# Causal masking of the probabilities by GpSimd selects instead of TensorE mask products

## The chip, the core and the metric

The kernel runs on one core of a Trainium2 chip. The metric is the device time of one execution in microseconds (us), as a median over runs. Engines are called as the profile calls them: PE is TensorE (PEld its weight loads), DVE VectorE, ACT ScalarE, POOL GpSimd, SP the engine that issues most DMAs.

## The reference, cut to what matters

```
x = x + layernorm(attention(layernorm(x)))      # 32 batches of 512 tokens, 256 wide
x = x + layernorm(moe(layernorm(x)))            # 16 experts, 2 chosen per token, and a shared one

attention: q = rope(x Wq + bq), 16 heads of 16;  k, v = 4 groups, each used by 4 heads
    scores = q k^T / 4
    scores = where(causal, scores, -inf)        # key position <= query position
    out = softmax(scores) v Wo + bo
```

## The kernel before

**Turns.** The program runs in turns. Turn c holds the attention of batch c, and beside it earlier stages of batches c+1 to c+3 (layer norm, projections, row maxima) and later stages of batches c-1 and c-2 (output projection, second layer norm, routing, scatter to the expert lists). A turn has 44 slots (g, e): g is one of 4 key groups, e one of the 11 exponential units of the group. Slot order is the instruction order of all engines, each of which takes from it the steps that are its own. Each engine works strictly in this order and waits on semaphores for the others. What stands in a slot beside its exponential is written out by hand in tables: `MISC` (steps), `MAX_AT` (row-maximum units), `SIDE` (layer norm pieces, DMAs, splits). Turns 0 to 31 have exponentials. Behind them comes the expert phase, which has none.

**Attention of a batch.** q and k are split into three bf16 parts each, so that a bf16 product has nearly f32 precision. The parts are stored to DRAM and loaded back stacked (96 rows, `qs`, `ks`). Steps of a group g, with their names in the tables:

- M(g, u), six units: PE multiplies q by k into `ps_d` (two buffers), adds a mask product (`mask_max`, a very negative number above the diagonal), and DVE takes the row maximum. It runs one turn ahead for most groups.
- POOL splits the maxima of two groups into three parts (`split_max`); they become three more rows of `qs`.
- E(g, e): PE multiplies k by q, transposed, into `ps_a` (three buffers). Each product is followed by a mask product: `ident_bf` by `mask_exp`, 128x128, accumulated onto the diagonal block. ACT takes the exponential into `probs`, f32. There are 16 products and 16 mask products a group, 64 of each a turn.
- P(g, j), j the key tile: PE multiplies `probs` by v into `ps_out`; it waits until ACT has written that part of `probs`. ACT in turn waits, before it overwrites a part of `probs`, for the P of the group before (`weighed`).
- T(g): DVE transposes `ps_out` and takes reciprocals; W(g): POOL divides; R(pair): DVE transposes back; `op`: PE projects the output.

**Other steps that matter here.** `qe`, `kk`: PE projects q and k of batch c+2, DVE applies rope. `split0a/b/c`, `split1...`, `split2...` (q even, q odd, k): POOL adds the two rope halves into `rest` (a), casts `rest` to a bf16 part and subtracts it (b), and casts and subtracts again (c); each cast is a POOL tensor_tensor add of a zero column, six a turn. After split2c, SP stores the k parts (`store_k`), and in the next turn's slot (0, 5) waits for the stores and loads the stacks, which M(0, 0) needs. `root_proj`, `root_2`, `root_1`: POOL works out 1/sqrt of variances which DVE gathers (`moments_...`); the normalisations that use them (`norm_...`) run on ACT. `norm_1` feeds the transposes `xt` on PE. `cn` counts routed tokens (PE, then ten short DVE instructions ending in `slot`); POOL's scatter waits for them (its first instruction is the small add into `pool_cell`), then issues 8 indirect DMAs a turn.

Of the kernel before, what the change touches and what calls it, by code (L numbers as in the profile page):

```python
# [27 lines left out]
P = 128  # L28
# [54 lines left out]
    (3, 3): [("W", 1, 0), ("ht", 0, -1)],
    (3, 4): [("ht", 1, -1)],
    (3, 5): [("rg", 0, -1), ("mt", 0, 1)],
    (3, 6): [("vt", 0, 2), ("T", 2, 0)],
    (3, 7): [("rt", 0, -1)],
    (3, 10): [("W", 2, 0)],
}

MAX_AT = [[0, 0, 0, 3, 6, 10], [2, 3, 4, 5, 9, 9], [0, 3, 4, 5, 6, 7], [1, 2, 4, 6, 7, 9]]
# [4 lines left out]
    "load_x_res": (0, 6),  # L96
    "load_x": (0, 2),
    "store_q0": (2, 4),
    "store_h2": (3, 6),
    "store_q1": (3, 7),  # L100
    "store_k": (3, 8),
# [7 lines left out]
    "split0a": (1, 5),
    "split0b": (1, 9),  # L110
    "split0c": (2, 1),
    "split1a": (2, 6),
    "split1b": (3, 8),
    "split1c": (3, 8),
    "split2a": (3, 8),
    "split2b": (3, 9),
    "split2c": (3, 9),
    "norm_proj_a": (1, 9),
    "norm_proj_b": (1, 9),
    "norm_2_a": (2, 10),  # L120
    "norm_2_b": (2, 10),
    "norm_1_a": (3, 8),
    "norm_1_b": (3, 8),
    "weigh_choice_a": (0, 1),
    "weigh_choice_b": (0, 3),
    "plan_ends": (0, 9),
# [9 lines left out]
    "moments_2": (2, 5),  # L136
    "stats_1_a": (3, 0),
    "stats_1_b": (3, 1),
    "moments_1": (3, 3),
    "choose": (3, 10),  # L140
# [61 lines left out]
P_NO = count_of(("P",))  # L202

# [102 lines left out]
def layer(nc, a, out):  # L306
    ctx = ExitStack()
    with ctx:
# [32 lines left out]
        mask_exp = sb("mask_exp", [P, P], BF16)  # L341
# [26 lines left out]
def programs(nc, a, out, v):  # L368
# [4 lines left out]
    (ident, ident_bf, mask_max, mask_exp, before, ones_bf, iota_e, token) = (  # L373
        v[n] for n in ("ident", "ident_bf", "mask_max", "mask_exp", "before", "ones_bf", "iota_e", "token"))
# [8 lines left out]
    with ctx:  # L383
# [86 lines left out]
        weighed = sem("weighed")  # L470
# [132 lines left out]
    def _(pool):  # L603
# [6 lines left out]
        pool.memset(mask_exp[:, :], 0.0).then_inc(consts, 1)  # L610
# [7 lines left out]
        pool.wait_ge(consts, 11)  # L618
        for m in (ident, ident_bf):
# [20 lines left out]
        def split(b, unit, stage):  # L640
# [104 lines left out]
        for c in TURNS:  # L745
            for at, step, arg, ahead in TURN:
# [11 lines left out]
                if (c, at) == (B - 1, (2, 5)):  # L758
                    prepare_experts()
# [1225 lines left out]
```

## Time and profile before

| | us |
|---|---|
| median of three runs | 2498.98 |
| the runs | 2498.68, 2498.98, 2515.66 |
| the profiled execution, of it its span | 2516.8, 2515.0 |
| busy over the span: PE, DVE, POOL, ACT | 2301.2, 1935.4, 1690.8, 1396.8 |

The busy time is a union of intervals on an engine. Matmuls overlap each other, so a PE that reads as busy may still have room. The profiled execution is as long as the longest of the three runs and 17.8 us above the median.

### The profile page before, as it was taken

How to read it: one execution, taken by the hardware profiler on the slowest of the kernel's cores; microseconds unless marked ns; L12 is line 12 of the kernel's file. 1: busy time of each engine (PE TensorE's matmuls, PEld its weight loads, DVE VectorE, ACT ScalarE, POOL GpSimd, SP SyncE). 2: the span in 40 equal slices, each digit the busy share in tenths (PEclk: the TensorE clock that was granted, in tenths of full speed). 3: DMA queues.
4: the chain of work that ended last, by engine and by line, in shares of the span. 5: the costliest groups of instructions: out<-in, count | busy, mean ns of one | idle time of the engine just before them, and what ended most of it. 6: DMA issues, size and time to landing. Idle time of an engine off the chain costs nothing.

```text
span 2515.0 us, 57940 instructions
## 1 busy us (share of the span) xinstructions
PE 2301.2 (91%) x17882; PEld 1475.2 (59%) x17882; DVE 1935.4 (77%) x5145; ACT 1396.8 (56%) x3208; POOL 1690.8 (67%) x2888
## 2 busy tenths in 40 slices
PE   4899999999999999999999999998779889999997
PEld 2455555555555555555555555554658777777754
DVE  5788888888888888888988888875455444677778
ACT  1465666656666566665656656654435444444444
POOL 2557777677776777766767677744657555777776
PEclk7899999999999999999999999999899999999999
DMA  4446455565455644555444454342345455788877
GB/s 119 135 129 180 151 145 151 160 182 153 144 160 158 183 143 138 155 154 164 124 127 133 143 163 122 119 120 81 112 133 157 131 173 178 250 279 276 268 258 247
DMA packets 306382, 408.54 MB, mean 162 GB/s; under 512 B 28512, under 2 KB 254816, under 8 KB 305952
## 3 DMA queue, kind: packets, MB, share of 16 engines
q1 hardware_dynamic: 280064, 333.49, 45.0%
q0 software_dynamic: 26016, 71.34, 7.7%
q8 instruction: 151, 2.47, 0.4%
q14 instruction: 151, 1.24, 0.2%
HBM read 203.62 MB, written 182.75 MB: 154 GB/s over the span
## 4 chain that ended last, share of the span: by engine, by line
PE 50%; POOL 23%; DVE 9%; issue 8%; DMA 4%; ACT 3%; another core or an unknown queue 2%; SPq 1%; POOLq 0%; ACTq 0%; DVEq 0%
PE bank L1636 9%; PE ps_a L814 5%; PE ps_out L828 5%; PE ps_d L798 5%; PE bank L1650 5%; PE ps_d L844 4%; POOL q_parts L656 4%; PE ps_d L851 4%; DVE roped_q L1077 3%; POOL sorted_dram L727 3%; POOL rest L658 2%; PE bank L1617 2%; POOL guess L696 2%; POOL q_parts L658 2%
## 5 line engine op out<-in xcount | busy, mean ns | idle before, releaser
L941 ACT ACTIVATE probs<-ps_a 128x512 f32<-128x512 f32 (+1 forms) x1408 | 713.1, 558 | 444.9 <-PE ps_a L816 352.6
L1065 DVE TENSOR_REDUCE negmax<-ps_d 128x2 f32<-128x768 f32 (+3 forms) x768 | 773.2, 1032 | 151.3 <-PE ps_d L800 85.9
L814 PE MATMUL ps_a<-qs,ks 99*128 99x512 bf16 (+3 forms) x2048 | 516.2, 303 | 18.4 <-ACT probs L941 14.7
L798 PE MATMUL ps_d<-ks,qs 96*128 96x128 bf16 (+3 forms) x2048 | 489.2, 305 | 43.6 <-DMA qs<-q_stack_dram 26.6
L800 PE MATMUL ps_d<-mask_max,ident_bf 128*128 128x128 bf16 x2048 | 395.5, 222 | 0.0
L816 PE MATMUL ps_a<-mask_exp,ident_bf 128*128 128x128 bf16 x2048 | 388.5, 220 | 0.0
L1547 POOL DMA_INDIRECT y_dram<-ysb,to_row x286 | 286.7, 1002 | 90.7 <-issue 44.0
L828 PE MATMUL ps_out<-probs,va 128*32 128x512 f32 (+3 forms) x4096 | 332.8, 443 | 4.1 <-DVE by_token L1108 4.1
L798 PEld LDWEIGHTS ps_d<-ks,qs 96*128 96x128 bf16 x2048 | 202.8, 99 | 214.1 <-DVE negmax L1065 42.6
L814 PEld LDWEIGHTS ps_a<-qs,ks 99*128 99x128 bf16 x2048 | 199.6, 98 | 201.4 <-issue 64.4
L727 POOL DMA_INDIRECT sorted_dram<-h,slot x256 | 268.0, 1047 | 66.3 <-issue 65.1
L1636 PE MATMUL bank<-wgu,rows_t 128*128 x1144 | 301.7, 387 | 0.0
L1851 DVE TENSOR_TENSOR hid<-bank,gate 128x128 f32<-128x128 f32 x286 | 82.7, 289 | 240.7 <-ACT gate L1757 212.5
L816 PEld LDWEIGHTS ps_a<-mask_exp,ident_bf 128*128 128x128 bf16 x2048 | 201.7, 98 | 24.6 <-issue 19.9
L1650 PE MATMUL bank<-wd,hid_t 128*128 x572 | 178.1, 393 | 38.7 <-ACT hid_t L1763 31.4
L1636 PEld LDWEIGHTS bank<-wgu,rows_t 128*128 128x128 f32 x1144 | 198.3, 193 | 17.7 <-issue 0.4
L800 PEld LDWEIGHTS ps_d<-mask_max,ident_bf 128*128 128x128 bf16 x2048 | 203.2, 99 | 0.4 <-issue 0.3
L252 POOL TENSOR_TENSOR pool_cell<-zero_col 1x1 f32<-1x1 f32 x318 | 59.7, 188 | 202.6 <-DVE slot L1204 105.3
L828 PEld LDWEIGHTS ps_out<-probs,va 128*32 128x32 f32 x4096 | 107.9, 110 | 145.9 <-issue 86.1
L1757 ACT ACTIVATE gate<-bank 128x128 f32<-128x128 f32 x286 | 80.1, 280 | 157.4 <-PE bank L1636 101.6
L844 PE MATMUL ps_d<-h1t,wq 128*128 128x512 f32 x256 | 127.9, 627 | 43.2 <-DVE negmax L1065 42.3
L738 POOL TENSOR_TENSOR heads<-by_token,inverse 128x256 f32<-128x256 f32 x128 | 81.0, 632 | 114.2 <-DVE inverse L1110 114.0
(206 smaller groups left out, 4245.6 us busy)
## 6 DMA issues: line engine op xcount, KB each, us to landing
qs<-q_stack_dram SPq DMA_DIRECT2D x128, 384.0 KB
rows<-sorted_dram SPq DMA_DIRECT2D x286, 129.0 KB
y_in<-y_dram SPq DMA_DIRECT2D x32, 1024.0 KB
q_stack_dram<-q_parts SPq DMA_DIRECT2D x64, 384.0 KB, 2.8
x_in<-in_x SPq DMA_DIRECT2D x32, 512.0 KB
q_stack_dram<-q_parts SPq DMA_DIRECT2D x64, 256.0 KB, 3.0
x<-in_x SPq DMA_DIRECT2D x32, 512.0 KB
h_dram<-h SPq DMA_DIRECT2D x32, 512.0 KB
```

Of the source, the lines that this page charges most:

```text
L727: pool.indirect_dma_start(out=sorted_dram[b // SPLIT_AT][:, :], in_=h2[:, k, j, :], in_offset=None, out_offset=bass.IndirectOffsetOnAxis(a ...
L798: pe.matmul(ps_d[:, number % 2, at:at + width], qs[0:KR, b % 2, h, j * P:(j + 1) * P], ks[0:KR, b % 2, g, 0:width], start=True, stop=False)
L800: ins = pe.matmul(ps_d[:, number % 2, at + j * P:at + (j + 1) * P], ident_bf[:, :], mask_max[:, :], start=False, stop=True)
L814: pe.matmul(ps_a[:, number % 3, at:at + width], ks[0:KM, b % 2, g, j * P:(j + 1) * P], qs[0:KM, b % 2, g * HG + h0 + k, j * P:T], start=Tr ...
L816: ins = pe.matmul(ps_a[:, number % 3, at:at + P], ident_bf[:, :], mask_exp[:, :], start=False, stop=True)
L828: ins = pe.matmul(ps_out[32 * h:32 * h + 32, j * P:T], va[:, b % 3, j, g * 32:(g + 1) * 32], probs[:, at:at + width], start=(j == 0), stop ...
L844: ins = pe.matmul(ps, wq[:, c, arg, :] if step == "qe" else wkv[:, c, :], h1t[:, c, :], start=(c == 0), stop=(c == NC - 1))
L941: act.activation(probs[:, at:at + nh * width], ps_a[:, number % 3, 0:nh * width], ACT.Exp) \
L1065: dve.tensor_reduce(negmax[:, g // 2, j, at:at + nh], src, AX_X, ALU.max, negate=True) \
L1547: pool.indirect_dma_start(out=y_dram[:, :], in_=ysb[:, k, :], in_offset=None, out_offset=bass.IndirectOffsetOnAxis(ap=to_row[k][:, 0:1].bi ...
L1636: ins = pe.matmul(ps_gu[t % 2][:, 0:2 * I], rows_t[:, t % 2, c, :], wgu[:, expert[t], c, :], start=(c == 0), stop=(c == NC - 1))
L1650: pe.matmul(ps_y[t % 2][:, 0:D], hid_t[:, t % 2, :], wd[:, expert[t], :], start=True, stop=True) \
```

## The change

The mask product of E is dropped, and with it `mask_exp`; ACT takes the exponential of unmasked scores above the diagonal too. A new step Z (`triangle`), 16 a turn, is one POOL affine_select in place over the diagonal blocks of the four heads of one (g, j): 128 partitions by 4 x 128 f32, everything above the diagonal becomes 0. It waits for the last exponential of its (g, j), and P now waits for it (`triangled`) in place of ACT. The six casts of the splits move from POOL to ACT (`cast`), so a split goes POOL, ACT, POOL, ACT, POOL. All three tables get new slots.

```diff
-        mask_exp = sb("mask_exp", [P, P], BF16)
 MISC = {
+    (0, 3): [("Z", 15, -1), ("Z", 14, -1)],
...
-    (3, 10): [("W", 2, 0)],
+    (3, 10): [("Z", 13, 0), ("W", 2, 0)],
 SIDE = {
...
-    "root_1": (3, 9),
+    "root_1": (3, 5),
...
+    "cast2c": (3, 10),
 def split(b, unit, stage):
...
-                steps.did(pool.tensor_tensor(parts[k], r, zero_col[0:n, :].to_broadcast([n, T]), ALU.add))
-                steps.settle()
                 steps.did(pool.tensor_tensor(parts[2] if k == 1 else r, r, parts[k], ALU.subtract))
+        def triangle(b, g, j):
+            pool.wait_ge(a_taken, A_NO["E", (g, LAST_OF_J[j]), b] + 1)
+            width = T - j * P
+            own = probs[:, PROBS_AT[j]:PROBS_AT[j] + HG * width].rearrange("p (h w) -> p h w", h=HG)[:, :, 0:P]
+            pool.affine_select(out=own, in_=own, compare_op=ALU.is_ge, fill=0.0, base=0,
+                               pattern=[[0, HG], [1, P]], channel_multiplier=-1).then_inc(triangled, 1)
 def score_exp(b, g, u):
...
-                pe.matmul(ps_a[:, number % 3, at:at + width], ks[0:KM, b % 2, g, j * P:(j + 1) * P],
-                          qs[0:KM, b % 2, g * HG + h0 + k, j * P:T], start=True, stop=False)
-                ins = pe.matmul(ps_a[:, number % 3, at:at + P], ident_bf[:, :], mask_exp[:, :],
-                                start=False, stop=True)
+                ins = pe.matmul(ps_a[:, number % 3, at:at + width], ks[0:KM, b % 2, g, j * P:(j + 1) * P],
+                                qs[0:KM, b % 2, g * HG + h0 + k, j * P:T], start=True, stop=True)
 def weigh(b, g, j):
-            pe.wait_ge(a_taken, A_NO["E", (g, LAST_OF_J[j]), b] + 1)
+            pe.wait_ge(triangled, Z_NO["Z", HG * g + j, b] + 1)
+        def cast(b, unit, k):
+            n = G * DH if unit == 2 else P
+            part = k_parts[:, k, :] if unit == 2 else q_parts[:, unit, k, :]
+            if unit == 0 and k == 0 and b >= 1:
+                act.wait_ge(parts_stored[(b - 1) % 2], PER_STORE * ((b - 1) // 2 + 1))
+            act.wait_ge(split_steps, SPLITS * (3 * b + unit) + 2 * k + 1)
+            act.copy(part, rest[0:n, :]).then_inc(split_steps, 1)
```

The first place is POOL around the turn's boundary. Before, from the k casts and subtractions (split2b, split2c) to the scatter (`pool_cell`, then the DMAs):

```order
L656 TENSOR_TENSOR k_parts_negmax_t<-rest,zero_col 64x512 [waits split_steps,ln_ready0]
L658 TENSOR_TENSOR rest<-rest,k_parts_negmax_t 64x512 [waits split_steps]
L656 TENSOR_TENSOR k_parts_negmax_t<-rest,zero_col 64x512 [waits split_steps]
L658 TENSOR_TENSOR k_parts_negmax_t<-rest,k_parts_negmax_t 64x512 [waits split_steps]
L738 TENSOR_TENSOR heads<-by_token,inverse 128x16x16 [waits headst_ready,inverse_ready] x2
L252 TENSOR_TENSOR pool_cell<-zero_col 1x1 [waits paused,h2_copied,slots_ready]
L727 DMA sorted_dram<-h,slot 166016x258 x2
```

The same place now, on POOL, from Z12 and split2a on (the selects are Z12, Z13, Z15, Z14 with Z0, Z1 with Z2):

```order
L680 AFFINE_SELECT probs<-probs 128x4x128 [waits a_taken]
L673 TENSOR_TENSOR rest<-roped_k_v_t 64x512 [waits split_steps,d_taken]
L680 AFFINE_SELECT probs<-probs 128x4x128 [waits a_taken]
L755 TENSOR_TENSOR heads<-by_token,inverse 128x16x16 [waits headst_ready,inverse_ready]
L667 TENSOR_TENSOR rest<-rest,k_parts_negmax_t 64x512 [waits split_steps]
L667 TENSOR_TENSOR k_parts_negmax_t<-rest,k_parts_negmax_t 64x512 [waits split_steps]
L680 AFFINE_SELECT probs<-probs 128x512 [waits a_taken]
L680 AFFINE_SELECT probs<-probs 128x4x128 [waits a_taken] x2
L755 TENSOR_TENSOR heads<-by_token,inverse 128x16x16 [waits headst_ready,inverse_ready]
L680 AFFINE_SELECT probs<-probs 128x4x128 [waits a_taken] x2
L268 TENSOR_TENSOR pool_cell<-zero_col 1x1 [waits paused,h2_copied,slots_ready]
L744 DMA sorted_dram<-h,slot 166016x258 x4
```

The casts are gone, selects stand on both sides of the subtractions and of W(3), and four DMAs of the scatter in place of two follow each other.

The second place is ACT around the same boundary. Before, from the exponential in slot (3, 10) over `norm_1` to the first slots of the next turn:

```order
L961 ACTIVATE gates<-gates,act_bias 128x64 [waits a_taken]
L941 ACTIVATE probs<-ps_a 128x512 [waits weighed,a_full]
L986 ACTIVATE h<-x_in,shift,rstd 128x256 [waits ln_ready0]
L986 ACTIVATE h<-x_in,shift,rstd 128x256 x3
L941 ACTIVATE probs<-ps_a 128x512 [waits weighed,a_full] x6
```

The same place now, on ACT:

```order
L958 ACTIVATE probs<-ps_a 128x512 [waits weighed,a_full] x2
L998 CAST k_parts_negmax_t<-rest 64x512 [waits split_steps]
L1012 ACTIVATE h<-x_in,shift,rstd 128x256 [waits ln_ready0]
L1012 ACTIVATE h<-x_in,shift,rstd 128x256
L958 ACTIVATE probs<-ps_a 128x512 [waits weighed,a_full]
L998 CAST k_parts_negmax_t<-rest 64x512 [waits split_steps]
L1012 ACTIVATE h<-x_in,shift,rstd 128x256 x2
L958 ACTIVATE probs<-ps_a 128x512 [waits weighed,a_full] x4
```

`norm_1` is cut in two halves, and a cast that waits for a POOL subtraction or addition stands ahead of each half.

## Rows read from the trace of the kernel before

**Rows 1.** Three stretches: length; busy us of PE, PEld, DVE, ACT, POOL; then clock.

```profile
137.72:1498.80 1361.08, 1299.36 (x11936) 774.32 (x11935) 1190.91 (x2790) 860.18 (x1759) 973.46 (x1629) 1.00 0.51 151
800.35:852.47 52.12, 49.99 (x462) 29.70 (x460) 45.54 (x107) 33.28 (x69) 37.72 (x64) 1.00 0.54 158
1700.00:2515.00 815.00, 718.84 (x3526) 535.02 (x3523) 488.65 (x1845) 366.93 (x1109) 536.75 (x937) 0.97 0.61 196
```

**Rows 2.** Groups by line and shape: busy us, mean ns of one, idle before.

```profile
L816 PE MATMUL ps_a<-mask_exp,ident_bf 128*128 128x128 bf16 x2048 | 388.5, 220 | 0.0
...
L972 ACT COPY h2t<-ps_a 128x512 f32<-128x512 f32 x64 | 37.6, 588 | 1.7 <-PE ps_a L880 0.6 <-issue 0.4
```

**Rows 3.** PE in order of time, one turn: start, duration.

```profile
809.06 0.86 PE L828 MATMUL ps_out<-probs,va 128*32 128x256 f32 x16
...
815.51 0.22 PE L816 MATMUL ps_a<-mask_exp,ident_bf 128*128 128x128 bf16 x1
815.57 0.38 PE L814 MATMUL ps_a<-qs,ks 99*128 99x512 bf16 x1
...
819.81 0.23 PE L798 MATMUL ps_d<-ks,qs 96*128 96x128 bf16 x1
```

**Rows 4.** POOL in order of time, the same turn; in brackets the idle time before.

```profile
807.69 1.15 POOL L658 TENSOR_TENSOR k_parts_negmax_t<-rest,k_parts_negmax_t 64x512 bf16<-64x512 f32 x1
...
812.18 0.62 POOL L738 TENSOR_TENSOR heads<-by_token,inverse 128x256 f32<-128x256 f32 x1 [2.76 <-DVE inverse L1110]
816.13 0.18 POOL L252 TENSOR_TENSOR pool_cell<-zero_col 1x1 f32<-1x1 f32 x1 [3.33 <-DVE slot L1204]
...
827.88 0.20 POOL L694 TENSOR_TENSOR var<-moments,eps 128x4 f32<-128x4 f32 x1 [2.81 <-DVE moments L1046]
...
835.43 1.05 POOL L656 TENSOR_TENSOR q_parts<-rest,zero_col 128x512 bf16<-128x512 f32 x1
836.57 1.16 POOL L658 TENSOR_TENSOR rest<-rest,q_parts 128x512 f32<-128x512 f32 x1
...
859.81 1.15 POOL L658 TENSOR_TENSOR k_parts_negmax_t<-rest,k_parts_negmax_t 64x512 bf16<-64x512 f32 x1
```

**Rows 5.** SP's queue in order of time, the same turn.

```profile
808.87 1.94 SPq L525 DMA_DIRECT2D k_stack_dram<-k_parts_negmax_t  x3
...
813.32 0.33 SPq L534 DMA_DIRECT2D ks<-k_stack_dram  x1
```

**Rows 6.** DVE in order of time, the same turn.

```profile
813.72 0.13 DVE L1181 COPY counts<-counts 128x16 f32<-128x16 f32 x1
...
815.89 0.17 DVE L1204 SCALAR_TENSOR_TENSOR slot<-expert,routed_pos 128x8 uint32<-128x8 f32 x1
...
817.83 0.69 DVE L1091 TENSOR_TENSOR proj<-ps_d,bo 128x512 f32<-128x512 f32 x1 [0.64 <-PE ps_d L851]
819.55 0.69 DVE L1091 TENSOR_TENSOR proj<-ps_d,bo 128x512 f32<-128x512 f32 x1 [1.03 <-PE ps_d L851]
...
826.53 0.96 DVE L1065 TENSOR_REDUCE negmax<-ps_d 128x2 f32<-128x768 f32 x1 [2.05 <-PE ps_d L844]
```

**Rows 7.** ACT in order of time, the same turn.

```profile
804.19 2.07 ACT L986 ACTIVATE h<-x_in,shift,rstd 128x256 f32<-128x256 f32 x4 [2.24 <-POOL shift L714]
806.17 3.76 ACT L941 ACTIVATE probs<-ps_a 128x512 f32<-128x512 f32 x8
```

**Rows 8.** POOL's first microseconds, the constants; the last row is from the groups.

```profile
1.43 0.21 POOL L612 MEMSET ones_bf<- 128x128 bf16 x1
1.57 0.10 POOL L613 MEMSET zero_col<- 128x1 f32 x1
...
2.61 0.29 POOL L623 TENSOR_SCALAR_AFFINE_SELECT mask_max<-mask_max 128x128 bf16<-128x128 bf16 x1
2.86 0.28 POOL L626 TENSOR_SCALAR_AFFINE_SELECT mask_exp<-mask_exp 128x128 bf16<-128x128 bf16 x1
...
L1539 POOL IOTA own_row<- 128x512 f32 x1 | 0.6, 567 | 0.0
```

More of the change, by code:

```diff
@@ L95 @@
     "load_stacks": (0, 5),
[L96 to L101, printed above, removed]
+    "load_x_res": (0, 4),
+    "load_x": (0, 5),
+    "store_q0": (2, 9),
+    "store_h2": (3, 3),
+    "store_q1": (3, 9),
+    "store_k": (3, 10),
     "scatter0": (0, 9),
-    "scatter1": (0, 10),
-    "scatter2": (0, 10),
+    "scatter1": (0, 9),
+    "scatter2": (1, 0),
     "scatter3": (1, 8),
     "root_proj": (1, 2),
-    "root_2": (2, 5),
-    "root_1": (3, 9),
[L109 to L120, printed above, removed]
-    "norm_2_b": (2, 10),
[L122 to L126, printed above, removed]
+    "root_2": (2, 4),
+    "root_1": (3, 5),
+    "split0a": (1, 6),
+    "split0b": (1, 10),
+    "split0c": (2, 3),
+    "split1a": (2, 5),
+    "split1b": (3, 3),
+    "split1c": (3, 6),
+    "split2a": (3, 9),
+    "split2b": (3, 10),
+    "split2c": (3, 10),
+    "norm_proj_a": (1, 8),
+    "norm_proj_b": (1, 8),
+    "norm_2_a": (2, 8),
+    "norm_2_b": (2, 10),
+    "norm_1_a": (3, 9),
+    "norm_1_b": (3, 10),
+    "weigh_choice_a": (0, 0),
+    "weigh_choice_b": (0, 2),
+    "plan_ends": (0, 10),
     "plan_tiles": (1, 0),
-    "plan_limits": (1, 7),
-    "stats_proj_a": (1, 2),
-    "stats_proj_b": (1, 4),
+    "plan_limits": (1, 8),
+    "stats_proj_a": (1, 0),
+    "stats_proj_b": (1, 1),
     "moments_proj": (1, 5),
-    "add_residual_a": (1, 9),
+    "add_residual_a": (1, 10),
     "add_residual_b": (1, 10),
@@ L135 @@
     "stats_2_b": (2, 0),
[L136 to L140, printed above, removed]
+    "moments_2": (2, 1),
+    "stats_1_a": (2, 6),
+    "stats_1_b": (2, 10),
+    "moments_1": (3, 0),
+    "choose": (3, 7),
+    "cast0b": (1, 9),
+    "cast0c": (2, 1),
+    "cast1b": (2, 9),
+    "cast1c": (3, 3),
+    "cast2b": (3, 9),
+    "cast2c": (3, 10),
 }
@@ L372, in programs @@
         v[n] for n in ("wq", "wkv", "bq", "bk", "rope", "wo", "bo", "gate_w", "act_bias", "wgu", "wd"))
[L373 to L374 removed]
+    (ident, ident_bf, mask_max, before, ones_bf, iota_e, token) = (
+        v[n] for n in ("ident", "ident_bf", "mask_max", "before", "ones_bf", "iota_e", "token"))
     (h2_std, h2_mean, counts, pool_cell, dve_cell, zero_col, tile_no, row_no) = (
@@ L751, in _ @@
                     divide(b, arg)
+                if step == "Z" and exists(b):
+                    triangle(b, arg // HG, arg % HG)
                 if step != "side":
@@ L999, in _ @@
                         double_weights(c - 1)
+                    if exists(c + 2) and c + 2 > 0:
+                        for unit in range(3):
+                            for k in range(2):
+                                if at == SIDE[f"cast{unit}" + "bc"[k]]:
+                                    cast(c + 2, unit, k)
                     for part in range(2):
```

33 lines of the change are left out of this document (8 added, 25 removed), and 23 rows, old and new, of the table MISC.

## The prediction

> **What bounds the kernel now.** I read the stretches first. From 137.72 to 1498.80 us PE is busy 95% of the time, DVE 87%, POOL 72%, ACT 63%; after 1700 us no exponential is left and the change has nothing to act on [rows 1]. So the place is the 32 turns of the first part. The same POOL instruction, the end of split2c, stands at 807.69 and at 859.81 [rows 4], so a turn takes 52.1 us. In that turn DVE is busy 45.5, POOL 37.7, ACT 33.3 us [rows 1].
>
> The timelines then say that PE's 50.0 us are not what closes the turn. A loop does, and it runs through POOL. (1) split2c ends at 808.84, SP stores the parts at once, loads the stacks from 813.32, and M(0, 0) starts on PE at 819.81 [rows 3 to 5]: 11.0 us. (2) From there maxima, statistics and a DVE wait of 2.05 us for a q projection that PE had put between them [rows 6] lead to `root_proj` on POOL at 827.88: 8.1 us. (3) From 827.88 POOL works without a wait longer than 0.2 us up to the next split2c, which ends at 860.96: 33.1 us [rows 4]. 11.0 + 8.1 + 33.1 is 52.2, the turn. A second path closes beside it: ACT waits 2.24 us for `root_1` before it can normalise [rows 7], and holds up exponentials meanwhile. POOL itself idles at three waits, 2.76, 3.33 and 2.81 us [rows 4], with 0.2 us elsewhere 9.1 in all, so its row of work with the gaps of its own is 43.0 us a turn.
>
> **What is removed from PE.** The groups give 388.5 us to the 2048 mask products, 220 ns each [rows 2], and that is the number not to use: the next matmul starts 0.06 us after one of them [rows 3], the rest is overlap. 64 x 0.06 = 3.8 us a turn, 123 us in all, and only as far as PE ends last, which it does in parts of the loop alone. PE falls to some 46 us by the modelled row.
>
> **What is added to POOL: the price of a select.** No row has one of 512 elements in four runs. From below: an iota of 512 columns, which only writes, took 0.57 us [rows 8]. From above: a select of 128 columns took 0.29 us and the next began 0.25 us later; four in a row would be 1.0 us. Between them: a memset grows from 0.10 to 0.21 us from 1 to 128 columns, 0.82 ns a column [rows 8]; 0.29 + 384 x 0.00082 = 0.61 us. I take 0.61, near the iota, because the iota row confirms the slope at the right length. 16 selects are 9.8 us a turn, between 9.1 and 16.
>
> **What leaves POOL.** Six casts, 1.05 us each with 0.09 to the next instruction [rows 4]: 6.8 us. POOL's row of work: 43.0 - 6.8 + 9.8 = 46.0 us. Two waits come with the new order whatever the others do. split2c follows split2b directly and has to wait for ACT's cast between them, one copy (0.59 us [rows 2]) and two handovers: 0.9 us. And W(3) comes after Z15, Z14 and Z0, but needs P(3, 2) and P(3, 3) (0.86 us [rows 3]) and DVE's transpose and reciprocal (about 1 us) after Z15 and Z14; Z0 covers 0.6 of it, and the scatter behind waits for `cn`: some 2 us. So POOL cannot turn in less than 46.0 + 0.9 + 2.0 = 48.9 us.
>
> **What is added to ACT.** Six casts at 0.5 to 0.6 us are 3 us on 33.3 busy of 52, which is free as work. As a wait it is not. A cast stands in ACT's row in front of exponentials, and waits for POOL. At the turn's boundary cast2c waits for split2b, and behind it are queued the second half of `norm_1`, then the exponentials of group 0; PE runs at most three `ps_a` buffers ahead of these, and `xt` needs `norm_1`. That makes a new loop. From the end of split2b: cast with handovers 0.8, two normalisations 1.05 (half of 2.07 [rows 7]), four exponentials 2.0 (0.47 to 0.5 each [rows 7]) until PE has a free buffer ahead of P(3, 2), then 0.2, P 0.86, transpose and reciprocal 0.96, the `cn` chain on DVE 2.35 (from 813.72 to 816.06 [rows 6]), handover 0.1: 8.3 us to the scatter's first instruction. From that to the next end of split2b POOL does all of its 46.0 us but Z15, Z14, Z0, Z1, Z2, W(3) and split2c: 41.1 us. Together 49.4 us.
>
> **What moves.** The stack loop becomes 11.0 + 2.9 + 33.3 = 47.2 us: statistics now stand ahead of M(0, 0), so only two maxima and the moments follow it, and the 2.05 us wait goes; POOL's part loses 6.8 us of casts and gains nine selects (5.5), W(2) (0.6) and the wait for cast2c (0.9). `root_1` goes from behind the splits to slot (3, 5), which ends the old wait of 2.24 us on ACT; next there is the wait for cast2c, priced above. On SP the two 512 KB loads of x change places around the stack loads, and q stores come a few slots later; the stack loads still start when the k stores have landed, so I put that at nothing; it would cost one issue, half a microsecond, if x_res came late. DVE loses nothing: 45.5 us and waits of 6.6 now. Of these the two at the output projection, 0.64 and 1.03 us [rows 6], stay, since PE's f32 products there keep their length, and some at q and k: about 48.5 us. PE's idle share stays small beside these, and its clock is granted in full in the turns [rows 1], so I put no clock loss into the sum. Constants, first turns and the expert phase: nothing.
>
> **Sum.** Four bounds on a turn: the new loop 49.4, POOL's row 48.9, DVE 48.5, the stack loop 47.2. They are close together, so some of their waits will add; I take 50.0, 0.6 above the longest. 52.1 - 50.0 = 2.1 us, times 32 is 67 us. The profiled execution of 2516.8 us would be 2450; it lies 17.8 us above the median of 2498.98, a difference that I have no row for, so I move the median: 2432 us.
>
> **Rivals.** *A dear select, POOL overflows: slower.* Strided runs of 128 columns may each pay what a separate select pays. POOL's row is 36.2 without selects, plus 2.9 of waits, plus 16 times the price: it passes 52.9 us, 1% slower, from 0.86 us on. At 1.0 us it is 55.1 us, +96 us: 2595. For it: the upper bound rests on the only selects in the trace. Against it: the iota and memset slopes. 16%.
>
> *The gain is eaten: no change.* At a price of 0.75 to 0.85 us the same formula gives 51.1 to 52.7 us a turn, 2467 to 2518. The same comes about at 0.61 if ACT's six waits for POOL hold up exponentials in the middle of the turn too (cast0b stands four slots behind split0a, which itself stands behind `root_proj`). 24%, about 2487. The Trainium skill (GPSIMD Engine Reference, "3.1 Elementwise — side-by-side cycle accounting") gives 769 ns for 512 elements in its best loop, and advises VectorE over GpSimd for elementwise work; no row here has that length with a read. By that price the row would be an estimate of 51.4 us and the gain some 20 us.
>
> *The waits overlap well, DVE sets the turn: faster still.* With the bound at DVE's 45.5 us and the output projection's waits alone, a turn is 47.5 us, -147 us: 2352. For it: PE now has room in every turn. Against it: POOL's 48.9. 16%.
>
> *PE was the bound after all:* then 3.8 us a turn come off, 2376, between the forecast and the case before; PE's 95% speaks for it, DVE's and POOL's bounds above 48 us against it. It is within the faster cases.
>
> **Chances.** Forecast 44%, its own range 2400 to 2465; with the faster rivals 60% for faster by over 1%; 24% within 1%, which is about what a measurement of this kernel can tell from no change; 16% slower. The range runs from DVE's bound, 2350, to a select of about 0.87 us, 2525.
>
> **What would show it.** In the profile after: selects of about 0.6 us; POOL the busiest row but DVE, some 41 us busy of a turn of 50; the turn's length from the same instruction in two turns; an ACT wait on POOL ahead of cast2c; POOL waits before W(3) and the scatter, hardly any elsewhere; M(0, 0) no longer at the end of the chain; PE busy well under 95%. It is wrong if a select is over 0.75 us, if PE waits for selects ahead of P in the middle of the turn, or if its clock drops.

## The result, and the profile after

| | before | after |
|---|---|---|
| median of ten runs each, us | 2502.09 | 2481.29 |
| ratio, 95% interval | 1 | 0.9907 [0.9876, 0.9937] |
| profiled execution, its span | 2516.8, 2515.0 | 2485.5, 2483.8 |
| mean granted clock of PE | 0.98 | 0.961 |

The kernel became faster by 0.9%, 21 us, where 67 were forecast. The span lost 31.2 us, and the instruction that begins a turn's scatter (the small add into `pool_cell`) shows where. It first stands at 188.58 before and at 177.23 after: 11.3 us are won ahead of it. Twenty-eight turns later it stands at 1654.38 and 1633.75: 9.3 us are won in 28 turns. The last 10.6 us are won behind that. So these 28 turns, out of the 32 from which 67 us were to come, gave 0.33 us each, from a mean of 52.35 to 52.02.

The stretches show why (length; busy us of PE, PEld, DVE, ACT, POOL; clock), first those 28 turns before:

```profile
188.58:1654.38 1465.80, 1398.78 (x12848) 833.45 (x12847) 1279.57 (x2993) 923.04 (x1887) 1054.31 (x1757) 1.00 0.51 150
```

and after: the 28 turns, two turns that follow each other, and three pieces of another turn:

```profile
177.23:1633.75 1456.52, 1346.54 (x11065) 737.94 (x11057) 1316.55 (x2993) 996.67 (x2053) 1161.21 (x2036) 0.97 0.51 151
279.52:330.04 50.52, 46.68 (x401) 25.84 (x395) 46.77 (x107) 35.91 (x74) 41.51 (x73) 1.00 0.56 166
330.04:382.04 52.00, 48.03 (x402) 26.34 (x395) 46.83 (x107) 35.91 (x75) 41.70 (x74) 0.97 0.54 159
...
660.00:662.00 2.00, 0.00 (x0) 0.00 (x0) 1.97 (x7) 1.48 (x4) 2.00 (x3) 1.00 0.00 0
662.00:664.00 2.00, 1.88 (x21) 0.96 (x21) 2.00 (x8) 0.49 (x1) 1.64 (x4) 0.75 0.42 140
664.00:666.00 2.00, 2.00 (x14) 1.05 (x9) 1.10 (x2) 0.45 (x1) 1.49 (x9) 0.50 0.75 253
```

A turn in which PE keeps its clock takes 50.2 to 50.8 us, and there are 5 of them in the 28; the other 23 stand at 0.94 or 0.97 and most take 51.6 to 53.1, as long as a turn before [rows 1]. In the pieces PE does nothing for 2 us and then runs at 0.50 of its clock, the level of 1.2 GHz, for some 3 us. PE in order of time shows the wait, and a product of 512 columns at either level:

```profile
662.12 0.34 PE L817 MATMUL ps_d<-ks,qs 96*128 96x384 bf16 x1 [2.44 <-DVE negmax L1096]
...
665.84 0.63 PE L817 MATMUL ps_d<-ks,qs 96*128 96x512 bf16 x1
...
667.00 0.38 PE L817 MATMUL ps_d<-ks,qs 96*128 96x512 bf16 x1
```

It is M(1, 2), which waits for DVE to free a `ps_d`. 25 of the 28 turns have this wait, 2.23 us or longer, and in one more M(1, 5) waits 3.06 us; the two without such a wait keep their clock, and so, for a reason that stays open, do three that have it. DVE is late because of one step ahead of it, the residual add, two instructions of 128x512:

```profile
652.94 4.13 DVE L1096 TENSOR_REDUCE negmax<-ps_d 128x2 f32<-128x768 f32 x4
656.98 3.05 DVE L1084 TENSOR_TENSOR x<-proj,x 128x512 f32<-128x512 f32 x2
```

POOL at the same time:

```profile
656.36 0.96 POOL L744 DMA_INDIRECT sorted_dram<-h,slot  x1 [0.30 <-issue]
657.34 1.01 POOL L755 TENSOR_TENSOR heads<-by_token,inverse 128x256 f32<-128x256 f32 x1
658.32 1.15 POOL L667 TENSOR_TENSOR rest<-rest,q_parts 128x512 f32<-128x512 f32 x1
659.43 1.69 POOL L680 TENSOR_SCALAR_AFFINE_SELECT probs<-probs 128x512 f32<-128x512 f32 x2
```

In the kernel before, the same two adds took 1.28 us, and beside them POOL issued DMAs (POOL, then DVE):

```profile
676.32 1.09 POOL L727 DMA_INDIRECT sorted_dram<-h,slot  x1 [0.17 <-issue]
677.72 1.45 POOL L727 DMA_INDIRECT sorted_dram<-h,slot  x1 [0.30 <-issue]
```

```profile
677.05 1.28 DVE L1053 TENSOR_TENSOR x<-proj,x 128x512 f32<-128x512 f32 x2
```

Behind the DMAs POOL now has W(0), a subtraction and two selects without a gap, and DVE's adds stand in the middle of them. In the two turns that have no long wait of PE the adds took 1.28 us, as before. The division of W(0) took 1.01 us in place of 0.62 [rows 4].

DVE's waits, against [rows 6]: those at the output projection stayed, and the 2.05 us for a q projection became 0.43.

```profile
643.40 0.69 DVE L1122 TENSOR_TENSOR proj<-ps_d,bo 128x512 f32<-128x512 f32 x1 [0.95 <-issue]
645.12 0.69 DVE L1122 TENSOR_TENSOR proj<-ps_d,bo 128x512 f32<-128x512 f32 x1 [1.04 <-issue]
...
651.74 1.28 DVE L1108 SCALAR_TENSOR_TENSOR roped_q<-ps_d,bq,rope 128x1024 f32<-128x1024 f32 x1 [0.43 <-PE ps_d L861]
```

The groups after give the new operations (busy us, mean ns): a select 0.66 us (median 0.63), a cast on ACT 0.61 to 0.63.

```profile
L680 POOL TENSOR_SCALAR_AFFINE_SELECT probs<-probs 128x512 f32<-128x512 f32 x512 | 336.9, 664 | 78.1 <-ACT probs L958 68.7
...
L1084 DVE TENSOR_TENSOR x<-proj,x 128x512 f32<-128x512 f32 x64 | 88.4, 1420 | 4.9 <-ACT proj L1012 4.9
...
L998 ACT CAST q_parts<-rest 128x512 bf16<-128x512 f32 x124 | 77.5, 625 | 46.7 <-POOL rest L669 27.0 <-POOL rest L667 18.9
```

POOL at the boundary, which answers to [rows 4], has the two waits that the prediction named, 0.83 for `cast2c` and 2.20 ahead of W(3); the scatter's is 0.31 where it was 3.33:

```profile
683.55 1.15 POOL L667 TENSOR_TENSOR k_parts_negmax_t<-rest,k_parts_negmax_t 64x512 bf16<-64x512 f32 x1 [0.83 <-ACT k_parts_negmax_t L998]
...
689.38 0.62 POOL L755 TENSOR_TENSOR heads<-by_token,inverse 128x256 f32<-128x256 f32 x1 [2.20 <-DVE inverse L1141]
...
691.63 0.18 POOL L268 TENSOR_TENSOR pool_cell<-zero_col 1x1 f32<-1x1 f32 x1 [0.31 <-DVE slot L1235]
```

The chain that ended last, by engine, before and then after, says that the way through POOL is gone and DVE stands in its place:

```profile
PE 50%; POOL 23%; DVE 9%; issue 8%; DMA 4%; ACT 3%; another core or an unknown queue 2%; SPq 1%; POOLq 0%; ACTq 0%; DVEq 0%
```

```profile
PE 57%; DVE 25%; issue 6%; POOL 5%; ACT 2%; DMA 2%; another core or an unknown queue 2%; SPq 1%; ACTq 0%; DVEq 0%; POOLq 0%
```

### The profile page after: what moved, and what is told of

It is laid out like the page before. It is cut to its first block, busy times and chain, and to the rows that moved or that the text cites. A ratio compares the mean times of both kernels' runs of the same rounds, so it can differ in the third digit from the quotient of the medians.

```text
span 2483.8 us, 54414 instructions
## 1 busy us (share of the span) xinstructions
PE 2233.5 (90%) x15834; PEld 1365.3 (55%) x15834; DVE 1977.5 (80%) x5145; ACT 1479.9 (60%) x3394; POOL 1816.3 (73%) x3212
## 3 DMA queue, kind: packets, MB, share of 16 engines
q14 instruction: 156, 1.28, 0.2%
## 4 chain that ended last, share of the span: by engine, by line
PE 57%; DVE 25%; issue 6%; POOL 5%; ACT 2%; DMA 2%; another core or an unknown queue 2%; SPq 1%; ACTq 0%; DVEq 0%; POOLq 0%
DVE negmax L1096 12%; PE bank L1667 9%; PE ps_out L845 7%; PE ps_d L861 6%; PE ps_a L833 6%; PE ps_d L817 6%; PE bank L1681 5%; PE ps_d L868 4%; DVE x L1084 3%; PE ps_d L819 3%; PE bank L1648 2%; DVE roped_q L1108 2%; PE ps_a L897 2%; PE bank L1733 2%
## 5 line engine op out<-in xcount | busy, mean ns | idle before, releaser
L817 PE MATMUL ps_d<-ks,qs 96*128 96x128 bf16 (+3 forms) x2048 | 501.2, 312 | 106.5 <-DVE negmax L1096 82.1
L833 PE MATMUL ps_a<-qs,ks 99*128 99x512 bf16 (+3 forms) x2048 | 464.0, 308 | 19.8 <-ACT h1t L989 8.4
L680 POOL TENSOR_SCALAR_AFFINE_SELECT probs<-probs 128x512 f32<-128x512 f32 x512 | 336.9, 664 | 78.1 <-ACT probs L958 68.7
L845 PE MATMUL ps_out<-probs,va 128*32 128x512 f32 (+3 forms) x4096 | 344.9, 455 | 9.7 <-POOL probs L680 9.0
L744 POOL DMA_INDIRECT sorted_dram<-h,slot x256 | 256.7, 1003 | 67.7 <-issue 67.7
L833 PEld LDWEIGHTS ps_a<-qs,ks 99*128 99x128 bf16 x2048 | 167.5, 100 | 224.2 <-issue 108.2
L1794 ACT COPY hid_t<-bank 128x128 f32<-128x128 f32 x286 | 75.3, 263 | 145.4 <-PE bank L1675 120.8
L1902 DVE SCALAR_TENSOR_TENSOR ysb<-bank,rows 128x256 f32<-128x256 f32 x286 | 138.3, 483 | 6.8 <-remote 3.7
L755 POOL TENSOR_TENSOR heads<-by_token,inverse 128x256 f32<-128x256 f32 x128 | 88.7, 693 | 71.1 <-DVE inverse L1141 70.5
L1681 PEld LDWEIGHTS bank<-wd,hid_t 128*128 128x128 f32 x572 | 105.4, 192 | 61.6 <-issue 49.0
```

The costliest lines, as they stand in the source:

```text
L680: pool.affine_select(out=own, in_=own, compare_op=ALU.is_ge, fill=0.0, base=0, pattern=[[0, HG], [1, P]], channel_multiplier=-1).then_inc( ...
L744: pool.indirect_dma_start(out=sorted_dram[b // SPLIT_AT][:, :], in_=h2[:, k, j, :], in_offset=None, out_offset=bass.IndirectOffsetOnAxis(a ...
L817: pe.matmul(ps_d[:, number % 2, at:at + width], qs[0:KR, b % 2, h, j * P:(j + 1) * P], ks[0:KR, b % 2, g, 0:width], start=True, stop=False)
L833: ins = pe.matmul(ps_a[:, number % 3, at:at + width], ks[0:KM, b % 2, g, j * P:(j + 1) * P], qs[0:KM, b % 2, g * HG + h0 + k, j * P:T], st ...
L845: ins = pe.matmul(ps_out[32 * h:32 * h + 32, j * P:T], va[:, b % 3, j, g * 32:(g + 1) * 32], probs[:, at:at + width], start=(j == 0), stop ...
L1681: pe.matmul(ps_y[t % 2][:, 0:D], hid_t[:, t % 2, :], wd[:, expert[t], :], start=True, stop=True) \
```

## The experiments

The questions: is it the clock that ate the gain; what sets the turn when the clock is full; and why is DVE's add long. Ratios are to the kernel before, run on the same chip; its median lay between 2490 and 2509 us from chip to chip, so runs are compared by ratio and by turn, not by their times alone.

### Idle products while PE waits

Nine bf16 products of 512 columns, whose results nobody reads, ahead of PE's wait:

```diff
 def score_max(b, g, u):
+            if (g, u) == (1, 2):
+                for _ in range(9):
+                    pe.matmul(ps_d[:, number % 2, T:2 * T], ident_bf[:, :], ks[:, b % 2, g, :], start=True, stop=True)
             if number >= 2:
                 pe.wait_ge(d_taken, number - 1)
```

> Nine 128x512 bf16 products that nobody reads are put on PE ahead of the wait of M(1, 2), into the half of ps_d that unit M(1, 0) leaves unused. Theory A (clock): in the changed kernel PE waits 2.44 us there in every turn for DVE, and in most turns its clock then falls to 1.2 GHz for some 3 us; turns with a clock of 1.00 take 50.5 us, those with 0.97 take 52.0. The nine products take some 1.95 us of the same 2.44, so the clock stays, the turns come to 50.5 us and the kernel to about 2440 us (0.976 of before). Theory B (POOL's row sets the turn, the clock is a symptom): the PE wait is filled, turns stay at 52, 2481 us. Theory C (PE is the bound): 1.95 us a turn longer, 2540 us.

2439.92 us, ratio 0.9787 [0.9773, 0.9801]. 24 of 28 turns take 50.6 or 50.7 us at full clock, and the mean is 50.92 where the changed kernel has 52.02. One turn, then PE around the wait:

```profile
637.55:688.14 50.59, 48.65 (x411) 26.71 (x404) 46.84 (x107) 35.98 (x75) 41.62 (x74) 1.00 0.55 167
```

```profile
657.42 2.11 PE L814 MATMUL ps_d<-ks,ident_bf 128*128 128x512 bf16 x9
660.05 0.34 PE L820 MATMUL ps_d<-ks,qs 96*128 96x384 bf16 x1 [0.53 <-DVE negmax L1099]
```

Work that nobody reads, put into the wait, takes 1.1 us off a turn, as theory A had it. The lost clock was the cost, and this kernel beats both others. With four products in place of nine:

> The changed kernel with four idle products in place of nine ahead of M(1, 2), some 0.9 us of work in place of 1.9. If what counts is that PE does not stand idle for the whole wait, four give part of the gain: 2440 to 2465 us, with some turns at 0.97. If any work in the wait keeps the clock, it is the 2440 us of nine; if nine are needed, the 2481 us of none.

2443.88 us, 0.9809 [0.9793, 0.9825], turns of 50.5 at full clock: four do as well. By the Trainium skill (TensorE: Matmul & The Clock Gate, "Part 1: The HAM clock gate"), the lower clock is the state of rest, which activity lifts; these two runs agree.

### Selects and mask products, each alone

Mask products back and no selects (the new order and ACT's casts alone):

```diff
-                if step == "Z" and exists(b):
-                    triangle(b, arg // HG, arg % HG)
...
+                ins = pe.matmul(ps_a[:, number % 3, at:at + P], ident_bf[:, :], mask_exp[:, :],
+                                start=False, stop=True)
...
-            pe.wait_ge(triangled, Z_NO["Z", HG * g + j, b] + 1)
+            pe.wait_ge(a_taken, A_NO["E", (g, LAST_OF_J[j]), b] + 1)
```

> The mask products are back on PE, the selects are gone and P waits for ACT as before; what is left of the change is the casts on ACT and the new order. Theory B: POOL loses 10.6 us a turn, its row no longer bounds, turns of 47.5 to 48.5 us, 2350 to 2390 us. Theory A: POOL was not the bound; the turn is decided by DVE's residual add beside POOL, PE's wait behind it and PE's clock; turns of 50 to 52 us, 2430 to 2490 us. Theory C (PE): 3.8 us a turn more than the changed kernel, 2600 us.

2466.33 us, 0.9893 [0.9878, 0.9908]; turns 51.6 at full clock, some 53.0 below it, a mean of 51.91. That is theory A; B and C are out. It also says what the exchange itself was worth as it ran: with the mask products on PE as before, the new order and ACT's casts give as much (0.9893) as the changed kernel with its selects (0.9907, a mean turn of 52.02). No run separates the order from the casts. The selects stay and the mask products come back too:

> Both the mask products and the selects: the changed kernel with the PE work of before put back. Theory A: the 3.8 us of PE work a turn lie mostly in time in which PE waits or would run at half clock, so the turn is 51 to 52.5 us with the clock at 1.00, 2450 to 2500 us: little or nothing was gained by taking the products away. Theory B: unchanged, 2481. Theory C: 3.8 us a turn more, 2600 us.

2583.69 us, 1.0362 [1.0348, 1.0376], a mean turn of 55.67. Theory A missed: here the two adds took 4.96 us, and PE waited 3.76 us for DVE behind them. The time is near theory C's 2600, but PE's work does not make it by itself, since the same products without selects gave 51.91. Neither of them (the selects dropped as above), with every probability 1:

```diff
-            act.activation(probs[:, at:at + nh * width], ps_a[:, number % 3, 0:nh * width], ACT.Exp) \
+            act.activation(probs[:, at:at + nh * width], ps_a[:, number % 3, 0:nh * width], ACT.Exp, scale=0.0) \
```

> The changed kernel with neither selects nor mask products; exponentials with scale 0, so every probability is 1 and the causal mask is left out. If the select's 3.8 us and the mask products' 3.65 us a turn add up separately, the turn is some 48.3 us, about 120 us less than with either, 2345 to 2375 us. If the loops through POOL and DVE that the prediction named set the turn, it keeps 50 to 51 us and the time is 2430 to 2460 us. A granted clock of 1.00 throughout would say that the select is what lowers it.

2449.74 us, 0.9842 [0.9816, 0.9868]; turns of 49.9 at full clock and of 51.3 and 52.4 below it, so the clock falls without selects too. The costs do not add up: with mask products the selects lengthen the mean turn by 3.76 us (55.67 over 51.91), without them by 0.55 (52.02 over 51.47). With the nine idle products:

> The kernel with neither selects nor mask products (every probability is 1, the causal mask is left out), with the nine idle products ahead of M(1, 2) that gave the changed kernel its clock back. It gives the price of the 16 selects in a turn at a full clock. If DVE's row sets the turn once the clock is full, the turn is 49.9 us, that of this kernel's own undisturbed turns, 0.7 below the 50.6 with selects, 2410 to 2425 us. If POOL's row sets it, taking away 10.6 us of selects takes 2 us or more, 2380 us or less.

2417.48 us, 0.9700 [0.9687, 0.9714], as DVE's row, its busy time in a turn, would have it:

```profile
580.34:630.26 49.92, 48.51 (x408) 26.72 (x404) 46.25 (x107) 35.87 (x75) 31.52 (x57) 1.00 0.54 163
```

POOL has 10.1 us less to do than with selects, and the turn is 0.67 us shorter, about what DVE lost (0.59). At full clock POOL's row does not set the turn. Put side by side at full clock, a turn is 52.1 us before, 51.6 in the new order with mask products, 49.9 without them and 50.6 with the selects: the mask products were worth 1.6 us, and the selects cost 0.7 of them.

### The order of before without its mask products

The mask products of E dropped and nothing in their place, every probability 1:

```diff
...
-                ins = pe.matmul(ps_a[:, number % 3, at:at + P], ident_bf[:, :], mask_exp[:, :],
-                                start=False, stop=True)
...
```

> The kernel before in its own order, with E's mask products dropped and nothing put in their place; exponentials with scale 0, so every probability is 1 and the causal mask is left out. The prediction's reading, by which a loop through POOL closes the turn at 52.1 us whatever PE does: a turn loses 0 to 1.5 us, 2445 to 2495 us. The rival, that PE's work closed the turn: it loses 3.6 to 3.8 us, some 2375 us. If PE's new idle time lowers its clock, turns go down less, with a granted clock under 1.00.

2486.90 us, 0.9984 [0.9965, 1.0003]. Two turns:

```profile
596.85:648.30 51.45, 47.07 (x397) 25.76 (x396) 45.62 (x107) 33.13 (x69) 37.51 (x63) 1.00 0.55 164
648.30:701.42 53.12, 48.61 (x397) 26.98 (x396) 45.64 (x107) 33.38 (x70) 37.51 (x64) 0.97 0.57 164
```

At full clock a turn is 51.1 to 51.5, 0.6 to 1.0 less than before, though PE lost 2.8 us of busy time: PE did not close the old turn. Turns with a clock of 0.97 take 52.5 to 53.1 and give the gain back. So neither the selects nor the new order are needed for the loss: it comes with less work on PE. Of 28 turns, the clock falls in 2 before and in 5 in the new order with mask products, against 9 here and 21 in the new order with neither.

### Moving what stands beside the add

POOL's DMAs elsewhere:

```diff
-    "scatter3": (1, 8),
+    "scatter3": (1, 10),
-    "split0b": (1, 10),
+    "split0b": (2, 0),
-    "cast0c": (2, 1),
+    "cast0c": (2, 2),
```

> scatter3 goes from slot (1, 8) to (1, 10), split0b from (1, 10) to (2, 0), cast0c from (2, 1) to (2, 2), so that POOL issues two indirect DMAs while DVE adds the residual, instead of dividing heads and subtracting. Theory A: the residual add of 128x512 f32, 0.68 us each in the kernel before, takes 3.05 us for two in the changed one because a POOL tensor_tensor runs beside it; apart they take 1.3 to 1.5 us again, PE's wait at M(1, 2) falls from 2.44 to about 1 us, the clock stays, turns of 49.5 to 50.5 us, 2410 to 2440 us. Theory B: POOL has the same work, 2481 us.

2497.54 us, 1.0025 [1.001, 1.004], DVE 47.7 us a turn: missed. The adds, which came 0.9 us before the DMAs ended, ran into what POOL does behind them and took 3.84 us. Next, W(0) and scatter2 moved so that DMAs surround the add:

```diff
-    (1, 6): [("T", 0, 0), ("qe", 0, 2), ("qe", 1, 2)],
+    (1, 6): [("T", 0, 0), ("W", 0, 0), ("qe", 0, 2), ("qe", 1, 2)],
...
-    (1, 10): [("W", 0, 0)],
...
-    "scatter2": (1, 0),
+    "scatter2": (1, 8),
```

> The changed kernel with two of POOL's steps moved, so that POOL issues DMAs where DVE does the residual add ahead of M(1, 2): W(0) goes from slot (1, 10) to (1, 6), scatter2 from (1, 0) to (1, 8). Theory 'POOL holds up DVE's add, PE waits, its clock falls': the two adds take 1.3 to 1.6 us in place of 3.05, DVE falls to some 45.5 us a turn, PE's wait ahead of M(1, 2) from 2.43 to 1 us or less, the granted clock is 1.00 in every turn, turns are 49 to 50.5 us, the time 2400 to 2440 us. Rival 'the add is long for another reason': the two adds keep 3 us, the time is the 2481 us of the changed kernel. Second rival: the scatter, now later, is late for the steps behind it on POOL, the add is short and turns are still 52 us.

2482.60 us, 0.9972 [0.9951, 0.9993]. The adds took 1.28 us and DVE 45.25, as the theory had it, but the turn stayed at 51.8 to 53.1 with a clock of 0.94 to 0.97: PE waits 1.16 us for DVE and then 1.29 for ACT in the same place. The long add was not alone in making PE wait: with a short one PE, which has lost its mask products, still runs ahead there. With nine idle products as well:

> The changed kernel with both edits: POOL's two steps moved so that DMAs stand beside DVE's add, and nine idle 128x512 products ahead of M(1, 2) that keep PE at work while it waits. If the shorter add already keeps the clock, the nine products cost up to 3 us a turn, 2440 to 2500 us. If some wait of over 2 us stays, they keep the clock at 1.00 and the time is that of nine products alone, 2440 us, or up to 1 us a turn better, 2405 us.

2465.36 us, 0.9897 [0.9871, 0.9923]: full clock, turns of 51.6, behind the run with idle products alone. Moving scatter2 made another wait: DVE now stands 1.39 us for M's products. W(0) alone moved, ahead of scatter3, with nine idle products and without:

```diff
-    (1, 8): [("mt", 1, 0)],
-    (1, 10): [("W", 0, 0)],
+    (1, 8): [("mt", 1, 0), ("W", 0, 0)],
```

> The changed kernel with nine idle products, and with W(0) on POOL ahead of the two DMAs of scatter3 in place of behind them, so that these DMAs stand beside DVE's residual add and nothing is late for W(0). Theory 'POOL holds up the add, and with a full clock DVE's row sets the turn': the two adds take 1.3 to 2.0 us in place of 3.09, DVE 45.2 to 46, the turn loses as much as DVE, 49.3 to 50.2 us, 2400 to 2430 us. Rival 'DVE's row doesn't set it': the adds are short, the turn stays at 50.6 us, 2440 us.

> The same move of W(0), without the nine idle products. If the long add alone makes PE wait and lose its clock, a short add brings most turns to a granted clock of 1.00 and the time to 2440 us or less. If PE, which has lost its mask products, runs ahead of DVE in this stretch anyway, the add is short, PE waits some 1.5 us and the clock still falls: 2460 to 2480 us.

2502.69 us, 1.0037 [1.0023, 1.0050], and 2536.28 us, 1.0176 [1.0161, 1.0190]: both missed, and both say why. The adds begin with the second DMA and last 4.99 us; DVE first, then POOL, in the run with idle products:

```profile
675.81 4.99 DVE L1086 TENSOR_TENSOR x<-proj,x 128x512 f32<-128x512 f32 x2
```

```profile
675.79 0.96 POOL L743 DMA_INDIRECT sorted_dram<-h,slot  x1 [0.30 <-issue]
676.77 1.17 POOL L666 TENSOR_TENSOR rest<-rest,q_parts 128x512 f32<-128x512 f32 x1
677.88 1.24 POOL L679 TENSOR_SCALAR_AFFINE_SELECT probs<-probs 128x512 f32<-128x512 f32 x2
679.08 1.15 POOL L666 TENSOR_TENSOR q_parts<-rest,q_parts 128x512 bf16<-128x512 f32 x1
```

POOL's last instruction ends at 680.23, and the second add 0.57 us later, less than the 0.64 that one takes beside DMAs. It was held off until POOL paused. Next the add itself moved between two maxima, with four idle products:

```diff
-MAX_AT = [[1, 1, 2, 4, 9, 10], [3, 3, 8, 9, 9, 9], [1, 2, 4, 5, 6, 9], [1, 2, 4, 6, 7, 9]]
+MAX_AT = [[1, 1, 2, 4, 9, 10], [3, 3, 8, 8, 9, 9], [1, 2, 4, 5, 6, 9], [1, 2, 4, 6, 7, 9]]
-    "add_residual_a": (1, 10),
-    "add_residual_b": (1, 10),
+    "add_residual_a": (1, 8),
+    "add_residual_b": (1, 8),
```

> The changed kernel with four idle products; DVE's residual add moves ahead of the last two maxima of its group, to slot (1, 8), where POOL issues the DMAs of scatter3, and one maximum moves up by a slot to make room. POOL's order is untouched. Theory 'the add is held up by POOL's instructions and DVE's row sets the turn': the two adds take 1.3 to 1.7 us in place of 3.04, DVE 45.3 us, a wait of up to 0.5 us for ACT's normalisation comes in, the turn is 49.4 to 50.0 us in place of 50.5, 2405 to 2425 us. Rival: the add is short, but maxima that come earlier leave PE to wait elsewhere, the turn is 50.5 us or more, 2440 us or more.

2575.11 us, 1.0283 [1.0245, 1.0321]. Missed: DVE waits 2.01 us for ACT's normalisation in place of 0.5, and the adds then still meet POOL's run (3.33 us), in turns of 54.5. The last of these gives the add to POOL, with four idle products:

```diff
+        def add_residual(b):
+            pool.wait_ge(proj_normed, b + 1)
+            pool.wait_ge(x_res_loaded, 16 * (b + 1))
+            for part in range(2):
+                own = slice(2 * part, 2 * part + 2)
+                pool.tensor_tensor(x1[:, own, :], proj[:, own, :], x1[:, own, :], ALU.add).then_inc(x1_ready, 1)
...
-            dve.tensor_tensor(x1[:, own, :], proj[:, own, :], x1[:, own, :], ALU.add).then_inc(x1_ready, 1)
+            dve.wait_ge(x1_ready, 2 * b + part + 1)
```

> The changed kernel with four idle products; the residual add moves to POOL, whole, with W(0) ahead of it and the two DMAs of scatter3 behind. DVE loses 3.0 us of 46.8 and waits for POOL instead. POOL gains two adds of 1.27 us, 44 us busy a turn, and DVE can begin its statistics some 1 to 2 us sooner than now. If DVE's row sets the turn: 48.8 to 50.0 us, 2390 to 2425 us. If POOL's row takes over (44 us with 6 to 7 us of waits): 50.5 us or more, 2440 us or more.

2497.32 us, 0.9964 [0.9940, 0.9987]. DVE's row fell to 44.6 us, and the turn rose to 51.9: everything on POOL behind the two adds (2.51 us) is late, ACT waits 3.06 us for a subtraction, and PE for ACT.

### The add itself

Nine idle products, and the add cut to 4 of 256 columns, then the same without idle products:

```diff
-            dve.tensor_tensor(x1[:, own, :], proj[:, own, :], x1[:, own, :], ALU.add).then_inc(x1_ready, 1)
+            dve.tensor_tensor(x1[:, own, 0:4], proj[:, own, 0:4], x1[:, own, 0:4], ALU.add).then_inc(x1_ready, 1)
```

> The changed kernel with nine idle products, in which the residual add leaves out all but 4 of the 256 columns (the residual of the attention is left out). Theory 'with a full clock DVE's row sets the turn': DVE loses 2.9 us and so does the turn, 47.6 to 48.3 us, 2345 to 2370 us. Rival 'a loop through POOL sets it': the turn loses less than 1 us, 2410 us or more.

> The same without the residual add but for 4 of 256 columns, and without the idle products. If the add alone makes PE wait ahead of M(1, 2), that wait goes from 2.43 us to nothing, the granted clock is 1.00 and the time that of the run with idle products or less. If PE runs ahead of DVE there for lack of mask products, some 1 us of wait is left and the clock may still fall in some turns.

2438.32 us, 0.9742 [0.9711, 0.9773], and 2465.64 us, 0.9830 [0.9797, 0.9863], with turns of 51.3 at a clock of 0.97. Both expectations rest on an add that costs nothing. It still took 2.71 us, with eight elements a partition each (DVE, then the turn):

```profile
650.04 2.71 DVE L1087 TENSOR_TENSOR x<-proj,x 128x8 f32<-128x8 f32 x2
```

```profile
632.71:682.90 50.19, 48.58 (x409) 26.71 (x404) 46.45 (x107) 35.93 (x75) 40.66 (x73) 1.00 0.56 167
```

In the first of the 28 turns, where the adds were not held up, the two took 0.25 us. So what costs is the wait beside POOL, not the work. Then a form with one input in the add's place:

```diff
-            dve.tensor_tensor(x1[:, own, :], proj[:, own, :], x1[:, own, :], ALU.add).then_inc(x1_ready, 1)
+            dve.tensor_scalar(x1[:, own, :], proj[:, own, :], 1.0, None, ALU.mult).then_inc(x1_ready, 1)
```

> The changed kernel with nine idle products, in which DVE's residual add of two SBUF inputs becomes a multiplication of one by 1.0 into the same place (the residual of the attention is left out; size and place as before). Theory 'POOL holds up what takes two inputs from SBUF, and DVE's row sets the turn': the two instructions take 1.4 us or less in place of 3.09, DVE 45.2 us or less, the turn 48.6 to 49.3 us, 2380 to 2405 us. If any DVE instruction is held up in this place, they stay near 3 us and the turn at 50.6. If they are short and the turn stays above 50 us, DVE's row doesn't set it.

2440.09 us, 0.9730 [0.9688, 0.9773]. It was held up as well, 2.54 us for two, so the theory that it takes two inputs fell (DVE, then the turn):

```profile
698.99 2.54 DVE L1087 TENSOR_SCALAR x<-proj 128x512 f32<-128x512 f32 x2
```

```profile
631.66:681.67 50.01, 48.55 (x410) 26.71 (x404) 46.26 (x107) 35.96 (x75) 41.07 (x73) 1.00 0.56 168
```

The Trainium skill (SBUF — State Buffer, "Who interferes with whom") names both forms, two inputs in SBUF and a one-input form in a 2-port mode, as taking a port pair that GpSimd also needs, and says: "Issue order, not op shape, decides who blocks." The three runs agree in that the form made little difference (3.09, 2.71 and 2.54 us for two), and 2.71 us for eight elements is its blocking and not a slower transfer.

**What sets the turn at full clock.** In the changed kernel's order the turn follows DVE's busy time, one for one:

| kernel | DVE busy | turn | difference |
|---|---|---|---|
| neither, nine idle products | 46.25 | 49.92 | 3.67 |
| one input, nine idle products | 46.26 | 50.01 | 3.75 |
| 4 columns, nine idle products | 46.45 | 50.19 | 3.74 |
| changed kernel, a turn at full clock | 46.77 | 50.52 | 3.75 |
| nine idle products | 46.84 | 50.59 | 3.75 |
| W(0) first, nine idle products | 48.73 | 52.48 | 3.75 |

Where PE has mask products (46.38, 51.55), where scatter2 is moved (45.92, 51.55) or POOL has the add (44.6, 51.9), the difference is larger: there another wait closes the turn. The rule also ends where the adds are short: in the two turns of the changed kernel in which they took 1.28 us DVE was busy for 45.9 us, and the turns still took 50.2 and 50.8.

## Why the prediction was wrong

**The step that failed** is "its clock is granted in full in the turns, so I put no clock loss into the sum". The trace of before shows the clock of a PE that has mask products to do. Even there, in the two turns of the 28 in which PE waited 2.4 and 2.6 us, and in no others, the clock was 0.97; the mean of 1.00 hid them. The prediction took 3.8 us a turn of them away, called PE's idle share small, and put a falling clock only among the things that would make it wrong. Idle products bring back 1.1 us a turn (52.02 to 50.92), 35 us over 32 turns, and 1.2% in the ratio (0.9907 to 0.9787). The run of the old order without masks says the same of before: 0.6 to 1.0 us won at full clock, 0.16% in the end, which its interval does not tell from nothing.

**"DVE loses nothing: 45.5 us"** failed too. DVE's row is 46.8 us after, because its two adds went from 1.28 to 3.05 us beside POOL. The bound put on DVE, 48.5, is 46.8 + 3.75 = 50.55: 1.3 more for the row, 0.75 more between its instructions. With the adds held up, this bound is the turn. By the prediction's own sum the turn was to be 50.0, set by a loop through ACT and POOL (49.4), so at full clock its length was off by 0.5 us and its owner was wrong.

**POOL's row.** The price of a select, 0.61, was 0.66; the bounds 0.57 to 1.0 held. The 769 ns of the Trainium skill (GPSIMD Engine Reference, "3.1 Elementwise — side-by-side cycle accounting"), which the prediction gave beside them, lay further off than the rows. That no row has that length with a read overlooks rows 4, where POOL's subtractions of 512 columns take 1.16 us with two inputs. The waits were there, 0.83 for 0.9 and 2.20 for 2.0. But 48.9 us for POOL was no bound that mattered: without selects the turn loses 0.67 us. The dear select, the rival on the slower side, is out.

**What closed the old turn.** That PE's work did not close it held: PE's products taken away alone were worth 0.6 to 1.0 us, within the range worked out for that run. That a loop through POOL did fits POOL's share of the last chain, which went from 23 to 5%, but no run takes work off POOL alone in the old order, so it is not shown. The rival with PE as the bound is out; so is the one in which DVE sets the turn at 47.5, which had the right engine and no add held up.

**"Constants, first turns and the expert phase: nothing".** Of the 31.2 us that the profiled span lost, 22 lie ahead of the first scatter and behind the 29th. Counted by exponentials, the first of which starts at 77.3 before and 76.0 after and the last at 1740.1 and 1716.5, the 32 turns lost 22.3 us, and 8.2 of these in the first two; for the first turns the step missed, and why they gained no run shows. The part behind the last exponential lost 7.6 us, but no run edits it and over all the runs it takes 742 to 775 us, so the record does not tell that from scatter.

**The gain is eaten** was the rival nearest to the time, 2487 us at 24%, but neither of its mechanisms, a select of 0.75 us or more or ACT's waits for POOL, is what the runs show; that its time came close is luck.

Left open: whether an order exists in which the adds meet only DMAs and nothing else is late. In one of the orders tried the adds took 1.28 us and another wait closed the turn, in three they met POOL's instructions after all (3.3 to 5.0 us), and with the adds on POOL ACT and PE waited for it.

## What to carry to other kernels

Work taken off an engine that is kept fast by being busy can slow down what is left: look in the trace for where that engine would wait next, and price the turn at the lower clock as a case of its own. A step moved on GpSimd moves what it does to VectorE's SBUF instructions beside it, so read both engines' rows side by side at each new place. And where several loops lie within 2 us, look over the variants for an engine whose busy time and the turn differ by a constant, as DVE's do here by 3.75 us.

## What the runs showed of the hardware

- In the changed kernel, waits of PE of 2.2 us or more, in turns in which it is otherwise busy, were followed by a stretch at the 1.2 GHz level in 23 of 26 cases. Shorter ones can be too: with 1.6 us (mask products, no selects) the clock fell in 4 of 27 turns. Four idle products of 512 columns ahead of the wait kept 2.4 GHz in 26 of 28.
- A DVE add on SBUF can be held off through several POOL instructions in a row, not one: 4.99 us for two adds against 1.28 beside DMAs, and 2.71 us for two adds of eight elements. In the same place POOL is held as well: its division took 1.01 us for 0.62.
- An affine_select of 128x512 f32 in place takes 0.66 us on average (median 0.63), also over four runs of 128 columns.
